# Moving the keys of the second cross-attention into the two RWKV scans, and summing the scan's last read-outs on TensorE

## Chip, cores and metric

One NeuronCore of a Trainium2 chip runs the whole program. The metric is device time in microseconds (us) of one launch.

## What is computed

Four layers follow each other on x, 4 sequences of 256 tokens by 256 channels (1024 tokens in all), with a context of the same shape:

```python
x = rwkv(x, ctx, L0)        # time mix with a scan over 256 steps, then a feed-forward
x = audio_attention(x, ctx) # 16 heads of 16
x = rwkv(x, ctx, L2)
x = xattn_block(x, ctx, ctx) # twice: 16 heads of 128, then a gelu MLP
```

The scan of the RWKV layer, per head (32 heads of 8 channels), and the part of the cross-attention that the change touches:

```python
def step(s, rkvw):
    r_t, k_t, v_t, w_t = rkvw
    a = k_t[:, :, :, None] * v_t[:, :, None, :]
    out = jnp.einsum('bhk,bhkd->bhd', r_t, u * a + s)
    return (a + w_t[:, :, :, None] * s, out)
...
m = jnp.mean(a4, axis=-1, keepdims=True)      # a4: the read-outs, 8 channels a head
var = jnp.mean((a4 - m) ** 2, axis=-1, keepdims=True)
...
qh = (layer_norm(x) @ wq + bq)
kh = (ctx @ wk + bk)       # depends on the context alone, in both cross-attentions
vh = (ctx @ wv + bv)
weights = softmax(qh kh^T / sqrt(128)); out = (weights @ vh) @ wo + bo
```

## The kernel before

The program writes each engine's instructions by hand, in order, with semaphores between them. Stages: RWKV 0, audio attention, RWKV 1, cross-attention 0 (16 heads, `a == 0`), cross-attention 1 (`a == 1`), MLP.

**The scan.** In `rwkv(li, ...)` the 256 steps of the recurrence are done by eight instructions on DVE, one for each k channel (`scan(k)`, L1484), over 128 partitions (sequence by head) and 8 x 256 elements. Round each there are a copy of its decay row by ACT (`scan_inputs(k)`, L1111 and L1112, which waits for the scan before it), the outer product of the next (`outer`, L1493), and the read-out (`readout`, L1501). The read-outs of k = 0 to 5 and a bonus term are added up in AS by POOL's accumulating DMAs (`sum_readouts`, L1870; one waits for the one before). The last two stay in MK[0] and MK[1].

**The tail of the scan.** AS, MK[0] and MK[1] lie in the scan's layout. SP turns each of them back with eight DMAs (`from_scan`, L457) into ATT, ATT6 and ATT7, 24 in all, and TensorE's `center` (L719) adds the three while it takes off the mean of each head, by three matmuls into each of four banks. Square, variance, logarithm and the output projection (L736, L573) follow. In RWKV 1 `bias_products` (L608) stands between the last key part and `center`.

**The keys of cross-attention 0** are made inside both scans. A key part is half a head: two f32 matmuls of 512 columns (`key_part`, L619; the profile has two records for each f32 matmul, so four for a part), a copy with bias by ACT (`key_out`, L1077) and a store to memory by SP (`store_keys`, L450). `KEY_STEPS` says how many parts follow each scan, KEYS_A = 16 in each layer, so 32 parts are 16 heads. TensorE waits for `read_out` of the step before, then for `k_staged` two parts back (two banks); ACT does the parts of step k-1 behind `scan_inputs(k+1)`. The weights of eight heads are loaded at once (L429). In the cross-attention the keys come back by `load_keys`, and ACT and POOL split them in two fp32r halves (L1250, L1907).

**The keys of cross-attention 1** are products inside it. The loop over pairs of heads (`attention_pairs`, `pair`) runs on every engine in eight slots a pair; `PROJ[a]` lists the projections of each slot, in which ("qk", odd) is half a head's keys: six fp32r matmuls of 512 columns (L853 to L855, `bank<-CTh,WQKh` and its two neighbours), a copy on ACT (L1262) and one on DVE (L1682). `PROLOGUE[1]` puts the keys of the first head before the first queries.

Of the kernel before, what the change touches and what calls it, by code (L numbers as in the profile page):

```python
# [5 lines left out]
F32 = mybir.dt.float32  # L6
F32R = mybir.dt.float32r
U8 = mybir.dt.uint8
ALU = mybir.AluOpType
# [3 lines left out]
P = 128  # L13
# [5 lines left out]
S = 8  # L19
# [24 lines left out]
KEYS_A = 16  # L44
SUMS = S - 2
KEY_STEPS = ((0, 0, 2, 3, 3, 3, 3, 2, 0), (2, 2, 2, 2, 2, 2, 2, 2, 0))


def build_program(nc, x_in, ctx_in, mask_in, prev_in, s0_in, const_in, wrk_in, vec_in, veca_in,
                  w1l_in, w3_in, wv_in, rows_in, bv_in, biasv_in, fc1_in, fc2_in, out):  # L50
    with ExitStack() as stack:
# [137 lines left out]
        KWR = AR[:, 14 * 2048 + 16:14 * 2048 + 16 + 2048].rearrange("p (n c d) -> p n c d", n=8, c=C)  # L189
        KRAW = KV1[:, 1, :].rearrange("p (r t) -> p r t", r=2)  # L190
        AS = XNT[:, :, :]
        ATT, ATT6, ATT7, SQ, SD, YT = (fm(i) for i in (9, 12, 10, 1, 11, 12))
# [6 lines left out]
        kd = nc.dram_tensor("keys_1", (H3, P, NTOK), F32, kind="Internal").ap()  # L199

        def key_parts(li, k):
# [20 lines left out]
        moved = {n: sem(f"moved_{n}") for n in ("w", "k", "v", "r", "sum", "late", "a0", "a1")}  # L222
        coef_ru, coef_rk, coef_sum, coef_ready, bonus_ready, scan_in, outer_dve, scanned, read_out, summed = (
            sem(n) for n in ("coef_ru", "coef_rk", "coef_sum", "coef_ready", "bonus_ready", "scan_in", "outer_dve",
                             "scanned", "read_out", "summed"))
# [15 lines left out]
        ld_kw, k_full, k_staged, kr_hi, kr_lo = (  # L241
            sem(n) for n in ("ld_kw", "k_full", "k_staged", "kr_hi", "kr_lo"))
# [91 lines left out]
        PROJ = [[[("v", 1)], [("v", 2)], [("qk", 4)], [("v", 3)], [("qk", 6)], [("qk", 8)], [("qk", 10)], [("v", 4)]],  # L334
                [[("v", 1), ("qk", 4)], [("v", 2), ("qk", 5)], [("v", 3), ("qk", 6)], [("qk", 7)], [("qk", 8)],
                 [("qk", 9)], [("qk", 10)], [("v", 4), ("qk", 11)]]]

        PROLOGUE = [[("v", 0), ("qk", 0), ("qk", 2)], [("qk", 1), ("qk", 3), ("v", 0), ("qk", 0), ("qk", 2)]]
        PLACE = {1: 0, 3: 1, 0: 2, 2: 3}

        def qk_count(a, I, n):

            if a == 0:
                return 4 * I + n // 2 + 1
            return 8 * I - 32 + (PLACE[n] if n in PLACE else n) + 1

        def slots(a, case):

            return [[x for x in PROJ[a][s] if case != "last" or not (x[0] == "qk" and x[1] >= 8 or x == ("v", 4))]
                    + ([("pb", s - 6)] if case == "last" and s >= 6 else [])  # L350
                    + ([("o", s - 3)] if case != "first" or s >= 3 else []) for s in range(8)]
# [9 lines left out]
        def products(a, case, s):  # L361

            if case == "prologue":
                at, before, line = 0, [None] * 4, PROLOGUE[a]
                todo = PROLOGUE[a]
            elif case == "end":
                at, before = len(PROLOGUE[a] + flat(a, "first") + flat(a, "last")), flat(a, "last")[-4:]
                line = todo = [("pb", 2), ("o", 5), ("pb", 3), ("o", 6), ("o", 7)]
            else:
                at = len(PROLOGUE[a]) + (0 if case == "first" else len(flat(a, "first")))  # L370
                before = ([None] + PROLOGUE[a])[-4:] if case == "first" else earlier(flat(a, "steady")[-4:])
# [5 lines left out]
        def wait_taken(eng, a, I, product):  # L377

            if product is not None:
# [3 lines left out]
                elif kind == "qk":  # L383
                    eng.wait_ge(qk_lo, 4 * I + n // 2 + 1 if a == 0 else 8 * I - 32 + n + 1)
# [18 lines left out]
        def _(sp):  # L403
# [24 lines left out]
            def load_key_weights(li):  # L428
                sp.dma_start(KWR.rearrange("p n c d -> p n (c d)"),  # L429
                             w3_in[8 * li:8 * li + 8, :, 1, :].rearrange("h p e -> p h e")).then_inc(ld_kw, 16)  # L430
# [4 lines left out]
            def rwkv_moves(li):  # L435
# [6 lines left out]
                load_key_weights(li)  # L442
# [1597 lines left out]
```

## Time and profile before

| | us |
|---|---|
| median of three runs (lowest, highest) | 1195.72 (1195.62, 1200.82) |
| the profiled execution's own time | 1199.92 |
| its span | 1198.1 |
| TensorE busy | 1084.7 (91% of the span) |
| VectorE busy | 858.5 (72%) |
| ScalarE busy | 680.1 (57%) |
| GpSimd busy | 345.8 (29%) |
| mean granted TensorE clock | 0.958 |

The span is from the first to the last instruction of that execution. A share of busy time is an average over stages that have different limits, so the stages are read apart: the two scans, their tails, and the two cross-attentions. The granted clock is a share of 2.4 GHz; 0.50 is 1.2 GHz.

### The profile page before, as it was taken

The page shows a single profiled execution, that of the slowest core. Times are in us where ns is not written, and L with a number is a line of the kernel's source. Part 1 is how long each engine was busy: PE and PEld are TensorE (multiplying, and loading weights), DVE is VectorE, ACT ScalarE, POOL GpSimd, SP SyncE. Part 2 cuts the span into 40 slices and gives each one's busy share as a digit, 9 for nine tenths or more (in the row PEclk, how much of TensorE's full clock was granted, in tenths as well). Part 3 has the DMA queues.
Part 4 walks back from the last instruction along what each step waited for, and adds up shares of the span by engine and source line. Part 5 has one row for each costly group of instructions (what it writes and reads, how often), then busy time and mean ns, then how long its engine had stood idle before and what let it go on. Part 6 is the DMA issues. An engine that isn't in the chain of part 4 may idle for free.

```text
span 1198.1 us, 20774 instructions
## 1 busy us (share of the span) xinstructions
PE 1084.7 (91%) x6624; PEld 840.3 (70%) x6624; DVE 858.5 (72%) x1858; ACT 680.1 (57%) x1630; POOL 345.8 (29%) x450
## 2 busy tenths in 40 slices
PE   6987788898879966988999999999999999999988
PEld 3444236655544432466999999997899999999868
DVE  6459937388763599486787777887777777777862
ACT  3454433476643424345777777775766666666761
POOL 1520000000005211011665555561433434334500
PEclk9998798999989987988999999999999999999989
DMA  6493970300023968630221222210100101010001
GB/s 227 56 121 70 223 163 0 115 2 1 2 80 38 137 185 193 158 100 24 88 72 55 68 69 67 70 27 15 36 23 27 31 26 35 22 61 5 6 1 36
DMA packets 52029, 81.86 MB, mean 68 GB/s; under 512 B 8962, under 2 KB 37124, under 8 KB 49796
## 3 DMA queue, kind: packets, MB, share of 16 engines
q1 hardware_dynamic: 50244, 68.54, 22.9%
q0 software_dynamic: 1728, 12.58, 5.2%
q8 instruction: 33, 0.54, 0.2%
q14 instruction: 24, 0.20, 0.1%
HBM read 44.40 MB, written 9.44 MB: 45 GB/s over the span
## 4 chain that ended last, share of the span: by engine, by line
PE 53%; DVE 2%; ACT 2%; SPq 1%; POOL 1%; issue 1%; DMA 0%; ACTq 0%
PE bank L853 15%; PE bank L855 14%; PE bank L854 14%; PE bank L923 5%; PE bank L573 2%; SPq L457 1%; PE bank L894 1%; PE bank L312 1%; PE bank L562 1%; POOL P L1926 0%; DVE XNT L288 0%; DVE AR L1484 0%; DMA AR<-AR 0%; PE bank L736 0%; ACT P L1286 0%
## 5 line engine op out<-in xcount | busy, mean ns | idle before, releaser
L1926 POOL TENSOR_TENSOR P<-P,RI 128x257 f32<-128x257 f32 x256 | 151.6, 614 | 231.6 <-DVE RI L1714 230.8
L1286 ACT ACTIVATE P<-bank,NM 128x257 f32<-128x257 f32 x256 | 119.3, 472 | 81.5 <-DVE NM L1703 79.4
L1708 DVE TENSOR_TENSOR PT3l<-bank,PT3h 128x512 fp32r<-128x512 f32 x128 | 87.0, 680 | 34.6 <-ACT PT3h L1276 34.6
L619 PE MATMUL bank<-CTF,AR 128*128 128x512 f32 x128 | 75.3, 749 | 38.5 <-ACT AR L1077 33.2
L562 PE MATMUL bank<-AR,WRK 128*128 128x512 f32 x208 | 98.0, 627 | 2.8 <-ACT AR L1103 2.8
L1703 DVE TENSOR_REDUCE NM<-bank 128x1 f32<-128x257 f32 x256 | 97.1, 417 | 3.6 <-PE bank L855 1.6
L1276 ACT CAST PT3h<-bank 128x512 fp32r<-128x512 f32 x128 | 75.8, 592 | 28.5 <-PE bank L923 28.5
L1696 DVE TENSOR_TENSOR X<-bank,X 128x512 f32<-128x512 f32 x128 | 86.9, 679 | 3.1 <-PE bank L894 3.1
L619 PEld LDWEIGHTS bank<-CTF,AR 128*128 128x128 f32 x128 | 29.6, 241 | 83.4 <-issue 83.4
L1849 POOL TENSOR_TENSOR AR<-AR 128x512 f32<-128x512 f32 x8 | 8.1, 1036 | 262.0 <-ACT AR L1064 262.0
L562 PEld LDWEIGHTS bank<-AR,WRK 128*128 128x128 f32 x208 | 41.9, 204 | 55.4 <-issue 54.3
L853 PE MATMUL bank<-PT3h,V3h 128*128 128x256 f32 x256 | 79.8, 312 | 0.0
L923 PE MATMUL bank<-CONST,P 128*128 128x128 f32 x512 | 77.3, 273 | 1.7 <-POOL P L1926 1.6
L853 PE MATMUL bank<-WVh,CTh 128*128 128x256 f32 x256 | 72.5, 283 | 2.9 <-DVE AR L1584 2.0
L1484 DVE TENSOR_TENSOR_SCAN AR<-AR,EPSC 128x2048 f32<-128x2048 f32 x16 | 71.7, 4484 | 3.0 <-ACT AR L1112 1.8
L853 PE MATMUL bank<-K3h,Q3h 128*128 128x258 f32 x256 | 72.5, 283 | 1.0 <-ACT P L1286 1.0
L853 PE MATMUL bank<-WOh,C3h 128*128 128x256 f32 x256 | 73.3, 286 | 0.0
L855 PE MATMUL bank<-K3h,Q3l 128*128 128x258 f32 x256 | 72.4, 283 | 0.0
L855 PE MATMUL bank<-WVh,CTl 128*128 128x256 f32 x256 | 72.3, 282 | 0.0
L854 PE MATMUL bank<-WVl,CTh 128*128 128x256 f32 x256 | 72.3, 282 | 0.0
L1690 DVE TENSOR_TENSOR V3l<-bank,V3h 128x512 fp32r<-128x512 f32 x64 | 44.2, 691 | 39.2 <-ACT V3h L1271 39.1
L854 PE MATMUL bank<-K3l,Q3h 128*128 128x258 f32 x256 | 72.1, 282 | 0.0
(208 smaller groups left out, 3265.7 us busy)
## 6 DMA issues: line engine op xcount, KB each, us to landing
AR<-AR SPq DMA_DIRECT2D x96, 128.0 KB, 5.5
XNT<-AR POOLq DMA_DIRECT2D x12, 1024.0 KB, 7.0
keys<-AR SPq DMA_DIRECT2D x32, 256.0 KB, 3.5
WQK<-in_w SPq DMA_DIRECT2D x32, 256.0 KB, 2.6
KV<-keys SPq DMA_DIRECT2D x16, 512.0 KB, 3.3
KV<-in_w SPq DMA_DIRECT2D x2, 2048.0 KB, 8.2
WV<-in_wv SPq DMA_DIRECT2D x16, 256.0 KB, 2.6
WO<-in_w SPq DMA_DIRECT2D x32, 128.0 KB, 2.0
```

What stands on the lines that cost most here:

```text
L562: last = nc.tensor.matmul(banks[bank][:, :], w[:, col + stride * c + P * m:col + stride * c + P * m + P], rhs[:, 4 * c + 2 * hf:4 * c + 2 ...
L619: last = nc.tensor.matmul(banks[1 + n % 2][:, :], KWR[:, h % 8, c, :], CTF[:, c, hf * HALF:(hf + 1) * HALF], start=(c == 0), stop=(c == C ...
L853: nc.tensor.matmul(out_, lh, rh, start=first, stop=False)
L854: nc.tensor.matmul(out_, lh, rl, start=False, stop=False)
L855: return nc.tensor.matmul(out_, ll, rh, start=False, stop=last)
L923: last = nc.tensor.transpose(banks[2][:, ss * T + tt * P:ss * T + (tt + 1) * P], P3[:, s % 2, tt, ss * P:(ss + 1) * P], IDENT)
L1276: nc.scalar.copy(PT3h[:, s % 2, :, :], banks[2][:, :].rearrange("p (s t) -> p s t", s=2)).then_inc(pt3_hi, 1)
L1286: nc.scalar.activation(P3[:, s % 2, tt, 0:T + 1], banks[tt][:, 0:T + 1], ACT.Exp, bias=NM3[:, s % 2, tt:tt + 1], accum_out=RS3[:, s % 2, t ...
L1696: nc.vector.tensor_tensor(X[:, v, :], banks[bank][:, :].rearrange("p (m d) -> p m d", m=2), X[:, v, :], ALU.add).then_inc(o_added, 1)
L1703: nc.vector.tensor_reduce(NM3[:, s % 2, tt:tt + 1], banks[tt][:, 0:T + 1], AX_X, ALU.max, negate=True).then_inc(s3_max, 1)
L1708: nc.vector.tensor_tensor(PT3l[:, s % 2, :, :], banks[2][:, :].rearrange("p (s t) -> p s t", s=2), PT3h[:, s % 2, :, :].bitcast(F32), ALU. ...
L1926: nc.gpsimd.tensor_tensor(P3[:, s % 2, tt, 0:T + 1], P3[:, s % 2, tt, 0:T + 1], RI3[:, s % 2, tt:tt + 1].to_broadcast([P, T + 1]), ALU.mul ...
```

## The change

`KEYS_A` becomes 32: each scan now makes the key parts of 16 heads, so that 64 parts cover both cross-attentions, and cross-attention 1 reads its keys from memory as cross-attention 0 does. `PROJ` and `PROLOGUE` lose their second entries, and `qk_count`, the waits, `take_high`, `take_low`, `keys_high`, `keys_low`, `qk_high`, `qk_low` and SP's `pair_loads` lose their cases for `a`. Weights for the parts come in four groups of four heads for each scan, in two buffers. TensorE's wait for `read_out` before the parts of a step is gone. In the tail TensorE adds AS, MK[0] and MK[1] by identity matmuls, ACT and DVE copy the sum to AS, and SP turns only that back, with eight DMAs, behind all key stores.

```diff
-KEYS_A = 16
+KEYS_A = 32
-KEY_STEPS = ((0, 0, 2, 3, 3, 3, 3, 2, 0), (2, 2, 2, 2, 2, 2, 2, 2, 0))
+KEY_STEPS = ((2, 0, 5, 5, 5, 5, 5, 5), (2, 4, 5, 5, 5, 4, 4, 3))
...
-        PROLOGUE = [[("v", 0), ("qk", 0), ("qk", 2)], [("qk", 1), ("qk", 3), ("v", 0), ("qk", 0), ("qk", 2)]]
+        PROLOGUE = [("v", 0), ("qk", 0), ("qk", 2)]
...
         @block.sync
+                        if n % 8 == 7 and n // 8 + 2 < 4 * (li + 1):
+                            load_key_weights(n // 8 + 2)
...
-                for k in range(S - 2):
+                for k in range(S):
                     store_keys(key_parts(li, k))
-                sp.wait_ge(summed, 16 * SUMS * (li + 1))
-                sp.wait_ge(outer_dve, 8 * (li + 1))
-                sp.wait_ge(scan_in, 16 * (li + 1))
-                from_scan(AS, ATT, lambda b: moved["sum"])
-                sp.wait_ge(read_out, 8 * li + 7)
-                from_scan(MK[0], ATT6, lambda b: moved["late"])
-                store_keys(key_parts(li, S - 2))
-                sp.wait_ge(read_out, 8 * li + 8)
-                from_scan(MK[1], ATT7, lambda b: moved[f"a{b // 2}"])
-                store_keys(key_parts(li, S - 1))
-                store_keys(key_parts(li, S))
+                sp.wait_ge(att_out, 4 * (li + 1))
+                from_scan(AS, ATT, lambda b: moved[f"a{b // 2}"])
...
         @block.tensor
+                def add_rows_up(src, first, last):
+                    for q in range(4):
+                        done = nc.tensor.matmul(banks[4 + q][:, :], IDENT, src[:, 2 * q:2 * q + 2, :], start=first,
+                                                stop=last, skip_group_check=True)
+                    return done
...
-                    else:
-                        pe.wait_ge(read_out, 8 * li + k)
...
                 if li == 1:
                     bias_products(1, 7)
...
+                if li == 1:
+                    pe.wait_ge(waux_out, 2)
+                pe.wait_ge(summed, 16 * SUMS * (li + 1))
+                add_rows_up(AS, True, False)
+                pe.wait_ge(read_out, 8 * li + S - 1)
+                add_rows_up(MK[0], False, False)
+                pe.wait_ge(read_out, 8 * li + S)
+                add_rows_up(MK[1], False, True).then_inc(totalled, 1)
+                pe.wait_ge(att_out, 4 * (li + 1))
+                for q in QUARTERS:
+                    c, hf = q // 2, q % 2
+                    if c == 0:
+                        pe.wait_ge(moved[f"a{hf}"], 64 * (li + 1))
+                    nc.tensor.matmul(banks[4 + q][:, :], CENTER, ATT[:, 4 * c + 2 * hf:4 * c + 2 * hf + 2, :],
+                                     start=True, stop=True).then_inc(centered, 1)
...
         @block.scalar
+                for k in range(S):
                     if k + 1 < S:
                         scan_inputs(k + 1)
...
+                    keys_out(k)
                 if li == 1:
                     bias_rows(1, 7)
-                keys_out(S)
+                for q in range(2):
+                    act.wait_ge(totalled, li + 1)
+                    nc.scalar.copy(AS[:, 2 * q:2 * q + 2, :],
+                                   banks[4 + q][:, :].rearrange("p (b t) -> p b t", b=2)).then_inc(att_out, 1)
...
         @block.vector
+                for q in (2, 3):
+                    dve.wait_ge(totalled, li + 1)
+                    nc.vector.tensor_copy(AS[:, 2 * q:2 * q + 2, :],
+                                          banks[4 + q][:, :].rearrange("p (b t) -> p b t", b=2)).then_inc(att_out, 1)
```

TensorE in RWKV 1, from the first `bias_products` on, before (L619 is a key part's matmul, L695 the bonus coefficients, L719 `center`, L736 the variance; a row's count is of instructions, each of them two records in the profile):

```order
L608 MATMUL bank<-KV,W1L 32x256 x16
L619 MATMUL bank<-CTF,AR 128x512 x4
L695 MATMUL bank<-AR,CONST 128x256 x8
L619 MATMUL bank<-CTF,AR 128x512 x28
L608 MATMUL bank<-KV,W1L 32x256 x16
L719 MATMUL bank<-AR,CONST 128x512 x12
L736 MATMUL bank<-AR,CONST 128x512 x4
```

and the same place now:

```order
L595 MATMUL bank<-KV,W1L 32x256 x16
L606 MATMUL bank<-CTF,AR 128x512 x4
L687 MATMUL bank<-AR,CONST 128x256 x8
L606 MATMUL bank<-CTF,AR 128x512 x60
L595 MATMUL bank<-KV,W1L 32x256 x16
L672 MATMUL bank<-XNT,CONST 128x512 x4
L672 MATMUL bank<-AR,CONST 128x512 x8
L717 MATMUL bank<-AR,CONST 128x512 x4
L724 MATMUL bank<-AR,CONST 128x512 x4
```

The 28 later matmuls of key parts are now 60, and twelve identity matmuls (L672) stand ahead of `center`, which has four (L717) in place of twelve.

SP in the first scan, before (`keys` is the memory of the keys, `AR<-in_w` the load of key weights, L457 `from_scan`):

```order
L429 DMA AR<-in_w 128x8x256
L450 DMA keys<-AR 128x512 x11
L457 DMA AR<-XNT 128x1x256 x8
L457 DMA AR<-AR 128x1x256 x8
L450 DMA keys<-AR 128x512 x3
L457 DMA AR<-AR 128x1x256 x8
L450 DMA keys<-AR 128x512 x2
```

and now:

```order
L423 DMA AR<-in_w 128x4x256 x2
L445 DMA keys<-AR 128x512 x8
L423 DMA AR<-in_w 128x4x256
L445 DMA keys<-AR 128x512 x8
L423 DMA AR<-in_w 128x4x256
L445 DMA keys<-AR 128x512 x16
L454 DMA AR<-XNT 128x1x256 x8
```

All 32 stores now stand ahead of the eight turning DMAs, and sixteen turning DMAs are gone.

## Rows read from the trace of the kernel before

**Rows 1.** The page: TensorE's busy time, and its granted clock in 40 slices.
```profile
PE 1084.7 (91%) x6624; PEld 840.3 (70%) x6624; DVE 858.5 (72%) x1858; ACT 680.1 (57%) x1630; POOL 345.8 (29%) x450
...
PEclk9998798999989987988999999999999999999989
```

**Rows 2.** Windows (stretch, us, busy of PE, PEld, DVE, ACT, POOL, clock, DMA): cross-attentions.
```profile
598.54:789.55 191.01, 191.01 (x1490) 183.35 (x1490) 154.47 (x397) 143.44 (x415) 109.57 (x150) 1.00 0.21 63
877.19:1101.58 224.39, 224.39 (x1634) 210.61 (x1633) 172.75 (x421) 147.07 (x414) 89.03 (x126) 1.00 0.11 31
569.71:826.01 256.30, 255.27 (x1958) 240.94 (x1957) 206.67 (x540) 189.78 (x550) 144.74 (x198) 1.00 0.20 61
844.20:1141.42 297.22, 296.53 (x2135) 274.63 (x2134) 229.41 (x569) 196.26 (x552) 124.81 (x173) 1.00 0.10 27
```

**Rows 3.** Lines, shapes apart, 877.19 to 1101.58: one of three groups of keys' matmuls.
```profile
L853 PE MATMUL bank<-CTh,WQKh 128*128 128x512 f32 x48 | 19.9, 415 | 0.0
```

**Rows 4.** Timeline (start, us), TensorE, between the cross-attentions: the second turning of rows.
```profile
832.45 1.03 PE L312 MATMUL bank<-CONST,XNT 128*128 128x128 f32 x8
```

**Rows 5.** Windows of the two scans, first scan to last read-out.
```profile
77.53:156.66 79.13, 57.74 (x147) 29.97 (x146) 76.43 (x30) 37.13 (x59) 7.14 (x8) 0.85 0.63 143
410.26:487.72 77.46, 54.98 (x129) 23.92 (x128) 76.45 (x30) 29.28 (x43) 8.41 (x8) 0.85 0.77 185
```

**Rows 6.** One line each: the scans, and the read-outs.
```profile
L1484 DVE TENSOR_TENSOR_SCAN AR<-AR,EPSC x16: 4482/4484/4485, 77.5 to 480.9; 128x2048 f32<-128x2048 f32 x16
...
L1501 DVE TENSOR_TENSOR AR<-AR x14: 2282/2283/2307, 98.1 to 485.4; 128x2048 f32<-128x2048 f32 x14
```

**Rows 7.** Timeline, TensorE: bursts of key parts in both scans.
```profile
111.50 5.37 PE L619 MATMUL bank<-CTF,AR 128*128 128x512 f32 x8 [4.87 <-issue]
120.72 6.14 PE L619 MATMUL bank<-CTF,AR 128*128 128x512 f32 x8 [3.86 <-ACT AR L1077]
...
148.00 10.54 PE L619 MATMUL bank<-CTF,AR 128*128 128x512 f32 x24 [3.71 <-ACT AR L1077]
...
479.06 7.10 PE L619 MATMUL bank<-CTF,AR 128*128 128x512 f32 x16 [3.73 <-ACT AR L1077]
```

**Rows 8.** Timeline, ACT: key parts behind the last decay copy of the second scan.
```profile
478.23 1.26 ACT L1077 ACTIVATE AR<-bank,VECA 128x512 f32<-128x512 f32 x2
```

**Rows 9.** Timeline, TensorE and ACT: both tails, up to the last `center`.
```profile
175.03 1.99 PE L719 MATMUL bank<-AR,CONST 128*128 128x512 f32 x4 [1.53 <-DMA AR<-AR]
...
486.09 7.09 PE L608 MATMUL bank<-KV,W1L 128*32 128x256 f32 x32
493.12 8.85 PE L719 MATMUL bank<-AR,CONST 128*128 128x512 f32 x20
501.15 0.60 ACT L1070 ACTIVATE AR<-bank 128x512 f32<-128x512 f32 x1 [6.05 <-PE bank L719]
502.24 1.98 PE L719 MATMUL bank<-AR,CONST 128*128 128x512 f32 x4 [0.27 <-DMA AR<-AR]
```

**Rows 10.** Timeline, SP: the last eight turning DMAs of each tail.
```profile
165.42 6.49 SPq L457 DMA_DIRECT2D AR<-AR  x8
...
493.28 5.96 SPq L457 DMA_DIRECT2D AR<-AR  x8
```

**Rows 11.** Windows of key bursts and of gaps between them.
```profile
118.90:125.70 6.80, 4.98 (x6) 2.19 (x7) 6.71 (x3) 2.25 (x3) 0.85 (x1) 0.50 0.80 167
144.10:148.00 3.90, 0.20 (x2) 0.03 (x1) 3.87 (x3) 2.72 (x4) 0.00 (x0) 1.00 1.14 231
```

**Rows 12.** Issues, 119 to 150.5: queues' packets, MB and share of 16 engines, then issues.
```profile
q0 software_dynamic: 576, 4.19, 66.0%
q1 hardware_dynamic: 1440, 2.62, 22.2%
XNT<-AR POOLq DMA_DIRECT2D x4, 1024.0 KB, 7.1
keys<-AR SPq DMA_DIRECT2D x10, 256.0 KB, 3.5
```

More of the change, by code:

```diff
@@ L221, in build_program @@
             sem(n) for n in ("proj_ready", "proj_out", "decay_e", "gate_th", "g_ready"))
[L222 to L223 removed]
+        moved = {n: sem(f"moved_{n}") for n in ("w", "k", "v", "r", "a0", "a1")}
+        coef_ru, coef_rk, coef_sum, coef_ready, bonus_ready, scan_in, outer_dve, scanned, read_out, summed, totalled, att_out = (
             sem(n) for n in ("coef_ru", "coef_rk", "coef_sum", "coef_ready", "bonus_ready", "scan_in", "outer_dve",
[L225 removed]
+                             "scanned", "read_out", "summed", "totalled", "att_out"))
         centered, squared, gvar, glog, ginv, gate_offset, gscaled, y_ready, wo_ready = (
@@ L618, in key_part @@
                 for c in range(C):
-                    last = nc.tensor.matmul(banks[1 + n % 2][:, :], KWR[:, h % 8, c, :], CTF[:, c, hf * HALF:(hf + 1) * HALF],
+                    last = nc.tensor.matmul(banks[1 + n % 2][:, :], KWR[:, h // 4 % 2, h % 4, c, :], CTF[:, c, hf * HALF:(hf + 1) * HALF],
                                             start=(c == 0), stop=(c == C - 1))
@@ L710, in rwkv @@
                     bias_products(1, 7)
-                def center(rows_, first, last):
-                    for q in QUARTERS:
-                        c, hf = q // 2, q % 2
-                        if last and c == 0:
-                            pe.wait_ge(moved[f"a{hf}"], 64 * (li + 1))
-                        if first and q == 3 and li == 1:
-                            pe.wait_ge(waux_out, 2)
-                        done = nc.tensor.matmul(banks[4 + q][:, :], CENTER, rows_[:, 4 * c + 2 * hf:4 * c + 2 * hf + 2, :],
-                                                start=first, stop=last, skip_group_check=True)
-                        if last:
-                            done.then_inc(centered, 1)
-                pe.wait_ge(moved["sum"], 128 * (li + 1))
-                center(ATT, True, False)
-                pe.wait_ge(moved["late"], 128 * (li + 1))
-                center(ATT6, False, False)
-                for n in key_parts(li, S):
-                    key_part(n)
-                center(ATT7, False, True)
+                if li == 1:
[13 more added lines that the diff above has]
+                                     start=True, stop=True).then_inc(centered, 1)
                 pe.wait_ge(k_staged, KEYS_A * (li + 1))
@@ L1931, in pair @@
                 final = isinstance(I, int) and I == 15
-                parts = 1 if a == 0 and case != "last" else 2
                 for s in range(8):
                     scale(I, s)
-                    if a == 0 and s in (1, 2):
+                    if s in (1, 2):
                         keys_low(2 * I + 1, 1, s - 1)
-                    if a == 0 and s in (5, 6) and case != "last":
+                    if s in (5, 6) and not final:
                         keys_low(2 * I + 2, 0, s - 5)
                     if s == 0 and not final:
-                        qk_low(2 * I + 2, 0, parts)
+                        qk_low(2 * I + 2, 0)
                     if s == 4 and not final:
-                        qk_low(2 * I + 3, 1, parts)
+                        qk_low(2 * I + 3, 1)
                     if s % 4 == 1:
@@ L1955, in _ @@
             keys_low(0, 0, 1)
-            qk_low(1, 1, 1)
+            qk_low(1, 1)
             for a in range(2):
```

176 lines of the change are left out of this document (74 added, 102 removed).

## The prediction
> **What bounds the kernel now.** I read the page first: TensorE is busy for 1084.7 us of 1198.1, and its granted clock dips in the slices of the RWKV layers but hardly in the last 20 [rows 1]. A share over the span says nothing about one stage, so I then took windows. I cut the cross-attentions where DVE inverts the sums of the first slot of a pair (L1714, which recurs once a pair). Six inner pairs take 191.01 us in cross-attention 0 and 224.39 us in cross-attention 1, TensorE is busy for all of both and at full clock, while DVE, ACT and POOL have time left [rows 2]. So TensorE's own work bounds both, and what distinguishes the second is the keys' matmuls [rows 3].
>
> In the scans it is the other way round. DVE is busy for 76.4 of 79.1 us and 76.5 of 77.5 us, TensorE for about 55 [rows 5]. One step is a scan of 4.48 us and an outer product and a read-out of 2.28 us each, of which each starts a little before the last has ended [rows 6]; the bursts of key parts that follow them, one a step, start (148.00 - 120.72) / 3 = 9.09 us apart [rows 7], and that is the step. Keys made there look free. Behind the last read-out, the tail runs in series: turning DMAs, then `center` [rows 9, 10]. Nothing else is running then, so what is queued ahead of `center` costs its full length.
>
> **Removed from cross-attention 1.** From the first pair's cut to the end of the last product it lasts 297.22 us, cross-attention 0 lasts 256.30 us [rows 2]. After the change both have the same list of products and the same loads, so I take the difference: 40.92 us. The count agrees: (224.39 - 191.01) / (3 x 48) = 0.232 us for a matmul of 512 columns [rows 2, 3], and 24 of them in an inner pair make 5.56 us. The splits go from DVE and ACT in cross-attention 1 to ACT and POOL, as in cross-attention 0, where POOL is busy for 144.74 of 256.30 us [rows 2]: hidden. Twelve more of the keys' matmuls, 2.8 us, go from between the cross-attentions, where they stand ahead of the second turning of rows at 832.45 [rows 4]. The rows are ready a little before, so I take 2.3 us, between 0 (the layer norm sets it) and 2.8. Together **-43.2 us**, bounds -40 and -44.
>
> **Added to the scans.** Per scan 16 parts. A part is two f32 matmuls, four records: 24 records in 10.54 us are 1.72 us a part at full clock (0.43 us a record after the first) [rows 7]; the same half head costs 6 x 0.232 = 1.39 us in the cross-attention. So TensorE does more work in all, and the gain must come from DVE's shadow. Five parts are 8.6 us, under the step of 9.09: they just fit, if the clock is full.
>
> *Scan 0.* The first two parts move up front. The next group waits for the audio keys, as before, and starts at 111.50, where two parts take 5.37 us, partly at half clock [rows 7]. From there the other 28 parts run without a gap, since two parts are always ahead in the banks while ACT copies decay rows: 116.9 + 28 x 1.72 = 164.9. DVE is through earlier, at 156.7 plus about 2 for one scan that waits for ACT behind five key copies: a cost that disappears behind TensorE. Then twelve identity matmuls, 24 records x 0.43 = 10.3 [rows 9]; all twelve wait, as the parts stand ahead of them. Then two copies each by ACT and DVE, 0.60 a copy plus a handover, 1.4 [rows 9]. Then eight DMAs: from their first issue to the last `center` it was 175.03 - 165.42 = 9.6 [rows 9, 10]. Sum: 164.9 + 10.3 + 1.4 + 9.6 = 186.2 against 175.03: **+11.2 us**.
>
> *Scan 1.* ACT reaches the group of the last two steps at 478.23 and TensorE resumes at 479.06 [rows 7, 8]. Of its seven parts two are ready by then, five remain: 479.06 + 8.6 = 487.6, about the end of the last read-out. But the bias products follow, 7.1, and a bank copy of 0.4, to 495.1; then 10.3, 1.4 and 502.24 - 493.28 = 9.0 [rows 9, 10]: 515.8 against 502.24, **+13.6 us**. Before, that wait was filled by turning the earlier read-outs.
>
> The two tails cost +24.8 us. Sixteen turning DMAs a tail go from SP: their only reader was `center`, and the eight left now start after the sum, so nothing is returned for them beyond what is counted. SP's stores and weight loads wait for copies and have nothing due behind them until the tail; by then the last store is out. The DVE work on gate offsets starts after the copies but ends in the shadow of the DMAs.
>
> **Sum:** -43.2 + 11.2 + 13.6 = -18.4 us on the profiled execution's 1199.92, so 1181.5. The median of the runs was 1195.72, 4.2 lower; **1177** there, which is my forecast. Bounds: tails between +16 (the early dip gone, a gapless hand-over) and +34 (below), attention -40 to -44: 1168 to 1190 about. A measurement can tell about 0.5%, 6 us, from no change.
>
> **The clock, weighed.** After 3.86 us idle the burst at 120.72 ran largely at 0.50, that is 1.2 GHz [rows 7, 11]; the gap from 144.10 to 148.00 was as long and the clock stayed at 1.00 [rows 11]. Idleness was there before each dip, but not each gap brought one. Now the gaps are at most 9.09 - 4 x 1.72 = 2.2 us. I take the full clock for all parts after the first two. The Trainium skill, "TensorE: Matmul & The Clock Gate", section "The HAM clock gate (the "warmup" mystery)", says that the throttled state is the default and that activity releases it; by it, the denser work would hold the clock, but the two parts moved up front, alone after a gap, and the start of each tail would be the exposed places, and the sum would be 2 to 4 us worse, 1179 to 1181. The trace bears it out only in part, by those two windows.
>
> **Rivals.**
> *Smaller gain: half clock comes back in the bursts of scan 1.* Steps with four parts leave gaps, and the dips of before came in bursts after gaps [rows 7, 11]. A dip at the last group adds up to 3.4 us to the tail, one at the identity sums as much again: tails +34, time 1187. For it: mean clock was 0.85 in both scans [rows 5]. Against: less idleness. Chance 0.13.
>
> *Slower: the parts never get the full clock.* At half, a part is 2 x 1.72 = 3.43 us, five are 17.2 against a step of 9.09. TensorE then sets the scans: scan 0 would have its last part at 111.5 + 30 x 3.43 = 214, 49 us later, scan 1 a similar amount, so 1177 + 98 = 1275. It decides the sign from the point where a part averages 1.72 + 18.4 / 56 = 2.05 us, which is a fifth of the time at half. Before, the scans were at a mean of 0.85 but with TensorE idle for a quarter of them [rows 5]. Chance 0.07, at 1200 to 1275.
>
> *DMA contention.* POOL's accumulating DMAs land in 7.1 us each; in the 31.5 us from 119 to 150.5 four of them took 66.0% of the engines' time, 5.2 us each, and SP's ten stores 22.2%, 0.7 us each [rows 12]. A step will now ask for 5.2 + 5 x 0.7 = 8.7 of its 9.09 us. If an accumulation took 10.6 from issue to issue, the five from 111 would end at 164, just when TensorE is free: hidden. At 12, 171: 6 us lost in each scan, time 1189. The Trainium skill, "DMA: Bandwidth & Descriptors", section "Issuing engines are not separate DMA queues", says that DMAs of all queues run on the same 16 engines and interleave. By that rule the stores stretch the accumulations by up to their own time, 3.5 us a step, to 10.6; whether they do so is open, since the rows have at most three stores a step. Chance 0.08.
>
> *Larger gain.* ACT now copies the second decay row before the audio values, on which DVE waited, and TensorE may come to its parts sooner and at full clock: tails +16, time 1168. Chance 0.14.
>
> *It does not do what it says.* If the keys came back too late or POOL fell behind, cross-attention 1 would keep its length and the tails would be pure loss, 1195.7 + 25 = 1220. Cross-attention 0 runs on the same path with TensorE always busy [rows 2]. Chance 0.02.
>
> **How the numbers follow.** The forecast has 0.56. The range 1167 to 1190 takes it, the larger gain and most of the clock and DMA cases, some 0.84. Faster by over 0.5% (under 1189.7): 0.56 + 0.14 + 0.11 + 0.05 = 0.86. Slower by over 0.5%: 0.07 + 0.02, less a little of the former near zero: 0.07. The rest, 0.07, is no change.
>
> **What would show it.** Right: inner pairs of cross-attention 1 take 31.8 us; 12 keys' matmuls less ahead of the second turning; parts 1.72 us apart from the third on; key parts end near 165 in scan 0 and eight us ahead of the identity sums in scan 1; from the last read-out to the last `center` 27 to 28 us in both, against 18.4 and 14.5 now. Wrong: windows of half clock inside the bursts, scans over 9.09 us apart after the fourth, a read-out that waits for `summed`, a TensorE gap in cross-attention 1 ended by a split of keys on POOL.

## The result, and the profile after

The change takes 1192.09 us (median of 20 runs, 1188.86 to 1198.72) where the kernel before takes 1198.66 beside it on the same chip (20 runs): a ratio of 0.9946, 95% interval 0.9931 to 0.9961, so 6.6 us faster. I had forecast 18.4 us less and a range from 1167 to 1190. The sign was right; the size was not, and the time lies outside the range. The three runs that I started from had a median 3 us below that of the 20, which include them; the rest of the miss is in the kernel. The profiled executions took 1199.92 us before and 1195.84 after, which is 3.8 above the median: they differ by 4.1 us, not 6.6, so the traces show some 2.5 us more of loss than the medians.

The page of the kernel after, to set beside [rows 1]:

```profile
PE 1089.6 (91%) x6576; PEld 825.6 (69%) x6576; DVE 835.4 (70%) x1830; ACT 699.6 (59%) x1666; POOL 374.6 (31%) x482
...
PEclk9999998999998999999999999999989999999989
```

I cut the program where [rows 2] cut it. Windows of the kernel after (columns as there): both scans from the first scan to about the last read-out, the six inner pairs of each cross-attention, and all from the first pair's cut to the end.

```profile
77.37:166.00 88.63, 75.60 (x198) 37.41 (x197) 76.44 (x29) 45.69 (x73) 7.15 (x8) 0.94 0.70 177
429.50:513.00 83.50, 72.21 (x193) 32.24 (x192) 75.90 (x29) 40.31 (x59) 9.13 (x8) 1.00 0.88 230
636.00:827.00 191.00, 191.00 (x1490) 183.34 (x1490) 153.80 (x397) 143.89 (x415) 109.73 (x150) 1.00 0.18 58
909.30:1100.30 191.00, 191.00 (x1490) 183.34 (x1489) 153.80 (x398) 143.88 (x415) 109.72 (x150) 1.00 0.18 59
607.20:1194.00 586.80, 574.34 (x4285) 538.06 (x4283) 443.08 (x1137) 419.44 (x1163) 297.33 (x403) 0.99 0.15 50
```

The two cross-attentions now take the same time to a hundredth. From the first cut to the end it was 1198.1 - 569.71 = 628.4 us and is 586.8: 41.6 us are gained. Everything ahead of the first cut has become 607.2 - 569.7 = 37.5 us longer, where the prediction had 24.8. That is where 12.7 us of the expected gain went in these two traces, and the windows of the scans show it: 88.6 and 83.5 us, while DVE is busy for the same 76 us as before.

TensorE in the first scan and its tail (timeline: start, length, engine, line, operation, count of records, idle before and its releaser; L606 is a key part, L672 the identity sums, L717 `center`, L724 the variance):

```profile
111.34 22.71 PE L606 MATMUL bank<-CTF,AR 128*128 128x512 f32 x48 [4.83 <-ACT AR L1024]
136.69 8.82 PE L606 MATMUL bank<-CTF,AR 128*128 128x512 f32 x20 [2.64 <-ACT AR L1060]
146.16 7.11 PE L606 MATMUL bank<-CTF,AR 128*128 128x512 f32 x16 [0.64 <-ACT AR L1060]
155.43 17.38 PE L606 MATMUL bank<-CTF,AR 128*128 128x512 f32 x36 [2.16 <-ACT AR L1060]
172.65 3.60 PE L672 MATMUL bank<-XNT,CONST 128*128 128x512 f32 x8
176.08 7.03 PE L672 MATMUL bank<-AR,CONST 128*128 128x512 f32 x16
189.93 5.51 PE L717 MATMUL bank<-AR,CONST 128*128 128x512 f32 x8 [6.82 <-DMA AR<-XNT]
195.28 3.60 PE L724 MATMUL bank<-AR,CONST 128*128 128x512 f32 x8
```

The parts start at 111.34, as predicted from 111.50, but they come in four bursts, with gaps that end when ACT copies a part (L1060), and are through at 172.65 instead of 164.9. The last burst also began at a granted clock of 0.58 (its window stands with those of the tail below). ACT, in turn, waited there (timeline of ACT, the three copies from which TensorE's gaps come, and one of scan 1; L1094 and L1095 are a scan's state and decay copies):

```profile
135.86 1.27 ACT L1060 ACTIVATE AR<-bank,VECA 128x512 f32<-128x512 f32 x2 [2.64 <-DMA keys<-AR]
...
145.32 0.69 ACT L1060 ACTIVATE AR<-bank,VECA 128x512 f32<-128x512 f32 x1 [0.64 <-DMA keys<-AR]
...
154.59 0.69 ACT L1060 ACTIVATE AR<-bank,VECA 128x512 f32<-128x512 f32 x1 [4.04 <-DMA keys<-AR]
155.18 0.19 ACT L1094 COPY AR<-S 128x8 f32<-128x8 f32 x1
155.26 1.89 ACT L1095 COPY AR<-AR 128x2040 f32<-128x2040 f32 x1
...
489.26 0.69 ACT L1060 ACTIVATE AR<-bank,VECA 128x512 f32<-128x512 f32 x1 [2.89 <-DMA keys<-AR]
```

A key part is copied to one of four staging buffers, and the copy waits until the store of the part four before it has landed. The row at 155.26 shows the second victim: the next decay row stands behind that copy in ACT's order, so DVE's scan waits too (timeline of DVE; L1463 is the scan, L1480 the read-out):

```profile
157.29 4.48 DVE L1463 TENSOR_TENSOR_SCAN AR<-AR,EPSC 128x2048 f32<-128x2048 f32 x1 [3.47 <-ACT AR L1095]
...
492.95 2.29 DVE L1480 TENSOR_TENSOR AR<-AR 128x2048 f32<-128x2048 f32 x1 [2.79 <-DMA XNT<-AR]
```

In the second scan the read-out also waits for the accumulation that still reads its buffer: 0.29, 2.79 and 2.55 us before the last ones, and the two steps that are longer than in the kernel before (9.48 and 11.98 us against 9.09) are those of the first two of these waits. The cause of both is seen in the issues, from 119 to 160, to set beside [rows 12] (queues, then issues with their median time to landing):

```profile
q0 software_dynamic: 576, 4.19, 49.8%
q1 hardware_dynamic: 3818, 6.05, 44.4%
issues: line engine op xcount, KB each, median us to landing
keys<-AR SPq DMA_DIRECT2D x20, 256.0 KB, 6.7
XNT<-AR POOLq DMA_DIRECT2D x3, 1024.0 KB, 10.3
AR<-in_w SPq DMA_DIRECT2D x2, 512.0 KB, 6.1
```

A store landed in 3.5 us and now takes 6.7; an accumulation took 7.1 and now takes 10.3, more than a step of 9.09. Four buffers last for 4 x 1.72 = 6.9 us of key parts, and the copy itself takes 0.69 of them: 6.2 us are left for a store that lands in 6.7 us and waits for its turn in the queue. The stretch also holds two loads of key weights, which the prediction's 8.7 us of DMA work a step left out.

### The profile page after: what moved, and what is told of

The parts are those of the page before. It is cut to its first block, busy times and chain, and to the rows that moved or that the text cites. A ratio compares the mean times of both kernels' runs of the same rounds, so it can differ in the third digit from the quotient of the medians.

```text
span 1194.0 us, 20705 instructions
## 1 busy us (share of the span) xinstructions
PE 1089.6 (91%) x6576; PEld 825.6 (69%) x6576; DVE 835.4 (70%) x1830; ACT 699.6 (59%) x1666; POOL 374.6 (31%) x482
## 4 chain that ended last, share of the span: by engine, by line
PE 52%; DVE 3%; DMA 3%; ACT 2%; POOL 1%; issue 0%; SPq 0%; ACTq 0%; DVEq 0%; POOLq 0%
PE bank L841 14%; PE bank L843 13%; PE bank L842 13%; PE bank L906 5%; DMA XNT<-AR 2%; PE bank L560 2%; PE bank L672 1%; PE bank L881 1%; PE bank L606 1%; PE bank L549 1%; PE bank L595 1%; DVE XNT L288 1%; PE bank L717 1%; POOL P L1900 0%; DVE AR L1463 0%
## 5 line engine op out<-in xcount | busy, mean ns | idle before, releaser
L1266 ACT ACTIVATE P<-bank,NM 128x257 f32<-128x257 f32 x256 | 119.5, 473 | 78.3 <-DVE NM L1677 75.7
L606 PE MATMUL bank<-CTF,AR 128*128 128x512 f32 x256 | 118.2, 618 | 24.3 <-ACT AR L1060 15.2
L606 PEld LDWEIGHTS bank<-CTF,AR 128*128 128x128 f32 x256 | 49.2, 196 | 91.8 <-issue 84.1
L1881 POOL TENSOR_TENSOR K3l<-KV,K3h 128x512 fp32r<-128x512 f32 x64 | 76.7, 1199 | 48.7 <-ACT K3h L1235 47.6
L841 PE MATMUL bank<-PT3h,V3h 128*128 128x256 f32 x256 | 82.2, 321 | 0.0
L1060 ACT ACTIVATE AR<-bank,VECA 128x512 f32<-128x512 f32 x64 | 43.2, 686 | 62.9 <-PE bank L606 47.3
L1463 DVE TENSOR_TENSOR_SCAN AR<-AR,EPSC 128x2048 f32<-128x2048 f32 x16 | 71.7, 4484 | 11.0 <-ACT AR L1095 9.6
```

The source lines that it names most:

```text
L606: last = nc.tensor.matmul(banks[1 + n % 2][:, :], KWR[:, h // 4 % 2, h % 4, c, :], CTF[:, c, hf * HALF:(hf + 1) * HALF], start=(c == 0), s ...
L841: nc.tensor.matmul(out_, lh, rh, start=first, stop=False)
L1266: nc.scalar.activation(P3[:, s % 2, tt, 0:T + 1], banks[tt][:, 0:T + 1], ACT.Exp, bias=NM3[:, s % 2, tt:tt + 1], accum_out=RS3[:, s % 2, t ...
L1881: nc.gpsimd.tensor_tensor(K3l[:, par, 2 * hf:2 * hf + 2, 0:T], KRAW[:, par, hf * HALF:(hf + 1) * HALF].rearrange("p (b t) -> p b t", b=2), ...
```

## The experiments

Two theories for the missing 12.7 us. **D**: the DMA engines; accumulations and stores stretch each other, which holds up staging and read-outs. **T**: TensorE and ACT; the parts themselves and the order of ACT's copies set the pace. Times are compared by the ratio to the kernel before on the same chip; 0.001 is 1.2 us. "Scan steps" are distances between starts of DVE's scans.

### A quarter of each store

```diff
-sp.dma_start(kd[n // 2, :, (n % 2) * HALF:(n % 2 + 1) * HALF], KST[:, n % 4, :]
+sp.dma_start(kd[n // 2, :, (n % 2) * 128:(n % 2 + 1) * 128], KST[:, n % 4, 0:128]
```

> The changed kernel, but each key part stores only its first 128 of 512 columns, and the cross-attentions read those four times over: same instructions, same waits, same bytes read later, a quarter of the bytes written in the scans (left out: three quarters of the keys). Theory D (the stores take the 16 DMA engines from POOL's accumulating DMAs and come back late for the four staging buffers): steps of the scans fall back to 9.09 us where no bonus is added, accumulations land in about 7 us in place of 8.7, the last key part of the first scan ends near 165 in place of 172.6, and the kernel gains about 12 us on the changed one, near 1180 where the kernel before has 1198.7. Theory T (TensorE's parts, its clock or the hand-over between TensorE and ACT set the scans): nothing changes, about 1192.

Measured: 1184.44 us, ratio 0.9879 (0.9863 to 0.9896), 8 us below the change. In the stretch from 119 to 160 accumulations landed in 7.5 us, stores in 3.3. All steps of scan 1 behind the bonus were 9.09 and its parts were through 78.3 us after the scan's start (81.7 in the change, 77.3 predicted); in scan 0 they ended at 166.8. This is theory D, though by 8 us and not the 12 expected, and ACT still waited twice for a store, 4.0 us in all.

### A quarter of each accumulation

The mirror image: stores whole, accumulations cut.

```diff
-nc.gpsimd.dma_start(AS, src, accum_op=ALU.add).then_inc(summed, 16)
+nc.gpsimd.dma_start(AS[:, 0:2, :], src[:, 0:2, :], accum_op=ALU.add).then_inc(summed, 16)
```

> The change with accumulating DMAs of 128 x 512 in place of 128 x 2048 (three quarters of the read-outs k = 1 to 5 and of the bonus are left out of the sum), stores whole. If it is the sharing of the 16 DMA engines that holds up scans and staging, this takes away three quarters of the larger part (5.2 of 8.7 us a step): no wait of ACT for a store, no wait for a sum, time 1184 as with quarter stores, or less. If stores are late for a reason of their own (their latency, four buffers), ACT goes on waiting for them and the time is above 1188.

Measured: 1184.52 us, ratio 0.9877 (0.9848 to 0.9906). TensorE in its first scan, and the stores from 119 to 160:

```profile
110.63 53.92 PE L606 MATMUL bank<-CTF,AR 128*128 128x512 f32 x120 [4.83 <-ACT AR L1024]
164.38 3.60 PE L672 MATMUL bank<-XNT,CONST 128*128 128x512 f32 x8
```

```profile
keys<-AR SPq DMA_DIRECT2D x23, 256.0 KB, 2.2
```

This is the prediction's step as it was written: 30 parts in one burst without a gap, ended at 164.4 (164.9 predicted), no scan wait beyond the two early ones. The stores are whole here, in the same queue and the same four buffers, and land in 2.2 us. So neither the stores alone nor SP's queue stopped the staging, but stores that shared the engines with accumulations of 1 MB. The weight loads were whole in both runs, so they alone do not stop it either; how much they add to the load was not tested. The Trainium skill, "DMA: Bandwidth & Descriptors", section "Issuing engines are not separate DMA queues", says that DMAs of all issuing engines interleave on the same 16 engines, and these two runs agree with it from both sides (either partner cut gives back 8 us).

### The kernel before, each part stored twice

```diff
+                        sp.dma_start(kd[H3 + n // 2, :, (n % 2) * HALF:(n % 2 + 1) * HALF], KST[:, n % 4, :]
+                                     ).then_inc(k_stored[n % 4], 16)
```

> The kernel before, each key part stored twice (the second copy is never read): the number of stores in a scan of the changed kernel, with TensorE's and ACT's work of the kernel before. Theory D: accumulations land in 8 us or more in place of 7.0, some read-outs or key copies wait for DMAs, and the kernel is 5 to 12 us slower than before, part of it from turning DMAs that queue on SP behind more stores (1.5 us a tail). Theory T: within 3 us of before, that queueing alone.

Measured: 1207.63 us, ratio 1.0073 (1.0056 to 1.0090). The issues of its first scan, in the stretch of [rows 12]:

```profile
keys<-AR SPq DMA_DIRECT2D x20, 256.0 KB, 5.5
XNT<-AR POOLq DMA_DIRECT2D x3, 1024.0 KB, 9.7
```

The accumulations are stretched here as well, from 7.1 to 9.7 us, yet all steps behind the bonus stay at 9.09: with two or three parts a step four buffers are more than a step's worth, and a read-out waits only for the accumulation of two steps before. The 9 us that it costs lie in the tails (from the first scan to the variance 6.0 and 3.8 us more than before, with the scans' steps unchanged), where ACT waits for stores that stand behind turning DMAs, 12.6 us at the longest (9.9 in the kernel before). So here the contention costs the scans nothing while neither buffers nor step are used up; the change used up both.

### Half the matmuls of a key part

```diff
-                for c in range(C):
-                    last = nc.tensor.matmul(banks[1 + n % 2][:, :], KWR[:, h // 4 % 2, h % 4, c, :], ...,
-                                            start=(c == 0), stop=(c == C - 1))
+                last = nc.tensor.matmul(banks[1 + n % 2][:, :], KWR[:, h // 4 % 2, h % 4, 0, :], ..., start=True, stop=True)
```

> The changed kernel, but a key part is one matmul in place of two (left out: the second half of the channels in all keys). TensorE's key work in the scans halves, the DMAs are as they were. Theory T: the steps fall to 9.09 us and the parts end with the last read-out, about 20 us less than the changed kernel, near 1172. Theory D: the steps stay as long as they are (ACT still waits for stores, read-outs for accumulations), only the stretch of parts behind the last read-out of the first scan shrinks, about 7 us less, near 1185.

Measured: 1176.01 us, ratio 0.9812 (0.9775 to 0.9850), 16 us below the change, between the two expectations. Parts ended at 161.9 and 496.7, but ACT now waited 23.5 us for stores (15.6 in the change), and the last three steps of scan 0 took 9.5, 9.6 and 10.9 us, two of scan 1 took 9.4 and 10.4. If TensorE had been the only bound, half its work would have ended scan 0 with DVE, near 158; it moved the wait to the DMAs. Half the matmuls were not half the time either: with more gaps the mean granted clock from the first part to the last of scan 0 was 0.85, against 0.94 in the change. So both bounds lie close together in scan 0: with the accumulations cut the parts end at 164.4, with TensorE relieved at 161.9, and with both at work at 172.6, later than under either. That they take turns is my reading of this; it would be why T explains part of it as well.

### The new tail alone

The kernel before with the identity sums, copies and eight turning DMAs of the change (its `add_rows_up`, `totalled` and `att_out` lines, as shown in the change).

> The kernel before with the new tail alone: 16 key parts a scan as before, then identity sums, four copies, eight turning DMAs. By the sum of the prediction: first tail 158.4 + 10.3 + 1.4 + 9.6 = 179.7 against 175.0, second 493.6 + 10.3 + 1.4 + 9.0 = 514.3 against 502.2, together 17 us slower than the kernel before, near 1215. If the tail was priced too low, more than that; if the new tail is as short as the old one, no difference.

Measured: 1216.58 us, ratio 1.0155 (1.0138 to 1.0172), 18.3 us slower. The working of the prediction's tails, which gives 17, holds: what had been turned in the shadow of the last steps is now in series.

### The change with the old tail

The converse: 32 parts a scan, but 24 turning DMAs with key stores between them, and no identity sums.

```diff
-                for k in range(S):
+                for k in range(S - 2):
                     store_keys(key_parts(li, k))
-                sp.wait_ge(att_out, 4 * (li + 1))
-                from_scan(AS, ATT, lambda b: moved[f"a{b // 2}"])
+                sp.wait_ge(summed, 16 * SUMS * (li + 1))
...
+                from_scan(AS, ATT, lambda b: moved["sum"])
...
```

> The change with the tail of before: 32 key parts in each scan and cross-attention 1 reading keys from memory, but 24 turning DMAs, key stores between them, and no identity sums. If the tail's price is the same beside more key parts as alone (18.3 us measured), the time is 1192 - 18 = 1174. If the old tail needed a queue free of stores (the stores of the last two groups wait behind turning DMAs that wait for sums and read-outs, staging fills and TensorE stops), part of it comes back: 1180 to 1190.

Measured: 1194.92 us, ratio 0.9959 (0.9934 to 0.9984): no gain on the change, and above both expectations. The waits of ACT for stores, of this kernel:

```profile
ACT AR L1067 <- DMA keys<-AR: 42.7, 10, 18.9
```

So the parts do not add up. With few parts the old tail is 18.3 us better; with many it blocks SP's queue ahead of the last stores (parts ended at 181.3 and 526.0) and gives all of it back. The new tail costs about as much as the free queue brings.

### Eight staging buffers in scan 1

```diff
+        KST2 = slot(2).rearrange("p (n t) -> p n t", n=4)
...
-                nc.scalar.activation(KST[:, n % 4, :], banks[1 + n % 2][:, :], ACT.Identity,
+                nc.scalar.activation(stage(n)[0], banks[1 + n % 2][:, :], ACT.Identity,
```

> The change with eight staging buffers in place of four in scan 1 (scan 0 as it was). If ACT's waits for stores (4 of 7.9 us in scan 1) are what stretches scan 1, they go and keys end up to 4.5 us earlier there: 1187.5 to 1189. If the waits are only the place where a slower DVE or TensorE shows, scan 1 keeps its length: 1192.

Measured: 1193.22 us, ratio 0.9947 (0.9922 to 0.9972), the same as the change. In scan 1 no copy of ACT waited for a store any more, and the parts were through 79.4 us after the scan's start instead of 81.7; DVE's waits for accumulations were 2.9 us in place of 5.6. The 2.3 us in the trace are too few for the runs to tell. More buffers take away the waits for stores, but not those for accumulations, which kept two steps at 9.5 and 10.4 us.

### Accumulating on POOL instead of by DMA

```diff
-nc.gpsimd.dma_start(AS, src, accum_op=ALU.add).then_inc(summed, 16)
+nc.gpsimd.tensor_tensor(AS, AS, src, ALU.add).then_inc(summed, 1)
```

> The change with the six additions into AS done by POOL itself (one add of 128 x 2048) in place of accumulating DMAs; stores and weight loads stay. POOL's add of 128 x 512 took 1.18 us in the projections, so about 4.7 us each, six in a scan, under a step of 9.09. DMA theory (accumulations and stores stretch each other and fill the staging buffers): stores land in 3 us, no scan waits for a sum, scan 1 has steps of 9.09, time 8 us or more below the change, about 1184 or less. Rival (the steps are stretched by TensorE and ACT alone): steps stay at 9.5 to 12.5, time as the change, 1192. Second rival (POOL's adds slow DVE's scans and read-outs): scan instructions above 4.48 us and time above 1192.

> The kernel before with the same additions on POOL. Its scans have steps of 9.09 set by DVE and TensorE waits for no store, so DMA theory and rival both expect no gain beyond the last sum's landing in the tail (up to 2 us): 1196 to 1198. If POOL's adds slow DVE, scans become longer than 4.48 us and the kernel slower, by what the adds overlap.

Measured: 1231.98 us (ratio 1.0279, 1.0237 to 1.0320) with the change and 1248.38 (1.0410, 1.0370 to 1.0451) on the kernel before. My expectation failed and the second rival held. DVE and POOL in the first scan of the changed kernel with these adds:

```profile
132.54 8.78 DVE L1463 TENSOR_TENSOR_SCAN AR<-AR,EPSC 128x2048 f32<-128x2048 f32 x1
...
145.93 8.77 DVE L1463 TENSOR_TENSOR_SCAN AR<-AR,EPSC 128x2048 f32<-128x2048 f32 x1
```

```profile
132.53 4.50 POOL L1844 TENSOR_TENSOR XNT<-XNT,AR 128x2048 f32<-128x2048 f32 x1 [4.42 <-DVE AR L1480]
145.92 4.50 POOL L1844 TENSOR_TENSOR XNT<-XNT,AR 128x2048 f32<-128x2048 f32 x1 [8.88 <-DVE AR L1480]
```

The step is 13.4 us: a scan that takes 4.48 alone takes 8.78 beside the add.

### Read-outs turned on two queues

From the above: keep all parts in the scans, turn read-outs as they come, and keep the longest wait, that for the sum, out of the stores' queue. The identity sums and the copies go, and `center` adds the three read-outs as in the kernel before.

```diff
+TURN = ((24, 29), (27, 32))
...
+                a, b = (KEYS_A * li + n for n in TURN[li])
+                store_keys(range(KEYS_A * li, a))
+                sp.wait_ge(scan_in, 16 * (li + 1))
+                sp.wait_ge(read_out, 8 * li + 7)
+                from_scan(sp, MK[0], ATT6, lambda b: moved["late"])
+                store_keys(range(a, b))
+                sp.wait_ge(read_out, 8 * li + 8)
+                from_scan(sp, MK[1], ATT7, lambda b: moved[f"a{b // 2}"])
+                store_keys(range(b, KEYS_A * (li + 1)))
...
                 sum_readouts(li)
+                pool.wait_ge(summed, 16 * SUMS * (li + 1))
+                pool.wait_ge(outer_dve, 8 * (li + 1))
+                from_scan(nc.gpsimd, AS, ATT, lambda b: moved["sum"])
```

> The change with the keys as they are, but the read-outs turned back as in the kernel before and on two queues: POOL turns the sum of the first six as soon as it is complete, SP turns the last but one read-out after the 24th key store (27th in scan 1) and the last one after the 29th (32nd), TensorE's centre adds the three. No identity sums, no copies. Theory (the old tail with the new keys gained nothing because key stores stood behind turning DMAs that wait for sums): key parts end near 172 and 511 as in the change, the last read-out is turned about 9 us after it ends, so the variance starts 1.8 us behind a centre at about 178 and 524, 15 us a tail earlier than in the change: 1192 - 30 = 1162, with bounds 1160 and 1175. Rival (turning DMAs beside stores and accumulations delay both, since the DMA engines are the limit): key parts end 5 or more us later in each scan, time 1175 to 1190.

Measured: 1178.72 us, ratio 0.9838 (0.9810 to 0.9867): 13 us below the change, and faster than both kernels, but not the 1162 that the theory gave: the rival's range has it, and in scan 0 its other mark too, key parts that end 6 us later. SP and TensorE in its first tail (L401 turning, L452 stores, L612 key parts, L711 `center`, L728 the variance):

```profile
149.88 9.30 SPq L452 DMA_DIRECT2D keys<-AR  x5
159.68 9.72 SPq L401 DMA_DIRECT2D AR<-AR  x8
169.44 4.63 SPq L452 DMA_DIRECT2D keys<-AR  x5
174.12 5.80 SPq L401 DMA_DIRECT2D AR<-AR  x8
```

```profile
158.16 10.58 PE L612 MATMUL bank<-CTF,AR 128*128 128x512 f32 x24 [2.17 <-ACT AR L1064]
173.86 5.16 PE L612 MATMUL bank<-CTF,AR 128*128 128x512 f32 x8 [5.12 <-ACT AR L1064]
178.85 10.46 PE L711 MATMUL bank<-AR,CONST 128*128 128x512 f32 x24
189.15 3.60 PE L728 MATMUL bank<-AR,CONST 128*128 128x512 f32 x8
```

Eight turning DMAs hold the queue for 9.7 us, TensorE stops for 5.1 behind full buffers, and the parts end at 178.9. The variance still starts 6.1 us sooner than in the change, since the identity sums, the copies and the turning behind them are gone; in RWKV 1 it starts 7.5 us sooner, counted from the first scan.

### Two ways to take the rest

The same with eight staging buffers in scan 1, and the same with all three turnings on POOL and SP's queue for stores alone.

```diff
-                from_scan(sp, MK[0], ATT6, lambda b: moved["late"])
-                from_scan(sp, MK[1], ATT7, lambda b: moved[f"a{b // 2}"])
...
+                from_scan(nc.gpsimd, MK[0], ATT6, lambda b: moved["late"])
+                pool.wait_ge(read_out, 8 * li + 8)
+                from_scan(nc.gpsimd, MK[1], ATT7, lambda b: moved[f"a{b // 2}"])
```

> The same with eight staging buffers in scan 1. In the change alone eight buffers moved nothing that the runs could tell. Here stores wait behind eight turning DMAs of SP (some 6 us, about as long as four parts), so with four buffers TensorE may stop once: up to 3 us faster than with four, or the same.

> All three turnings issued by POOL, behind its last addition, and SP's queue with stores alone. With SP turning the last two, ACT waited 33.8 us for stores and key parts ended at 178.9 and 503.1; POOL issued its eight turning DMAs in 4.3 us. Theory (what was left there was the queue, not the DMA engines): key parts end near 172.6 again in scan 0, the centre follows at once, the variance starts at 172.6 + 10.4 + 1.8 = 184.8 in place of 189.15; scan 1 the same or 2 us better. Time 1178.7 - 5 = 1174. Rival (the DMA engines themselves are full there): stores land as late as before and the time stays at 1178 or rises.

Measured: 1178.36 us (0.9828, 0.9800 to 0.9855) and 1179.44 (0.9821, 0.9793 to 0.9850); neither differs from the version above. With the turnings on POOL the rival held: parts ended at 180.3 in scan 0 although no turning stood in SP's queue, and stores landed in a median of 6.0 us over the program, against 4.9. POOL issues sixteen turning DMAs within some 9 us, and ACT then waits for store after store. This points to the DMA engines, and not a queue, as what is left in that tail; no run takes load off them there.

## Why the prediction was right and wrong

**Cross-attention, right.** 31.8 us for an inner pair as predicted, -41.6 us to the end of the program against -43.2 predicted. POOL's splits stayed hidden.

**The tails' series, right.** The new tail alone costs 18.3 us in the kernel before. In the change the way from the last part to the variance is 195.28 - 172.65 = 22.6 and 542.48 - 511.2 = 31.3 us; the prediction's terms, with the 1.8 us of the last `center` [rows 9], give 23.1 and 30.0.

**"From there the other 28 parts run without a gap", wrong.** This is the step that failed. I counted banks ahead of the copy and forgot the buffers behind it. Stores were costed by their share of the engines and called work with "nothing due behind them until the tail", but the store of part n has the copy of part n+4 due behind it. The parts ended 172.6 - 164.9 = 7.7 us late in scan 0: three gaps of TensorE, 2.64 + 0.64 + 2.16 = 5.4 us, and 1.8 us of lower clock behind the last of them (below) are most of it.

In scan 1 the term that failed is its twin, "479.06 + 8.6 = 487.6": it took steps of 9.09 us for granted. The parts ended (511.2 - 429.5) - 77.3 = 4.4 us late, of which 3.3 us are two longer steps, each with a read-out that waited for an accumulation, and 1.0 us is the first step (14.85 us in place of 13.86).

Together these are 12.1 of the 12.7 us that are missing. With accumulations cut to a quarter 0 and 1.1 of them are left, and the runs give back 8 us.

**The rival on DMA contention, right in its mechanism and wrong in its threshold and chance.** It had accumulations stretched by the stores' own 3.5 us to 10.6; 10.3 was measured. That it is so close is in part luck, since the 7.1 us that it starts from were taken beside two or three stores a step. But it let them end at 164, "just when TensorE is free", and gave a cost from 12 us on. It looked for the damage at the read-out alone. That is where it came in scan 1. In scan 0 it was the staging, and it goes on through ACT: a late copy delays the decay row, that delays DVE's scan, and the next group of parts starts later. I gave this rival 0.08; a load on the engines of 8.7 of 9.09 us, with twice the stores, stood in my own text and deserved the largest chance after the forecast.

**The clock, wrong for one burst and for the tails.** The prediction took the full clock for all parts after the first two. Behind the longest wait of ACT, where TensorE had been idle for 2.16 us, the last burst of scan 0 began at 0.58. In the tails `center` runs after 6.8 us without work. Windows of TensorE: the start of that burst, the sums, and `center`:

```profile
155.43:159.50 4.07, 4.07 (x6) 0.58 0.44 168
...
172.65:183.10 10.45, 10.45 (x25) 1.00 0.13 50
...
189.93:193.20 3.27, 3.27 (x4) 0.50 0.57 112
```

The burst's 36 records took 17.38 us, where 0.59 + 35 x 0.43 = 15.6 would have been full clock: 1.8 us. In `center` the clock was at 0.50, that is 1.2 GHz, and its eight records took 5.51 us, and 6.46 in the second tail, where the eight of the variance right behind took 3.60: 1.9 and 2.9 us. The prediction expected 2 to 4 us in all by the rule that it cites from the Trainium skill, "TensorE: Matmul & The Clock Gate", section "The HAM clock gate (the "warmup" mystery)", and expected them at the start of each tail. The trace agrees with the rule, in that the clock fell after pauses, but not with the place: the identity sums, which follow the parts at once, ran at 1.00, and the clock was low behind the turning DMAs. It hardly shows in the sum of the tail because two errors cancel: in scan 0 the turning itself was quicker than the 9.6 us taken from [rows 9, 10], and `center` began 5.5 us after the first issue. In `center` of the version with turned read-outs, which follows the parts at once, 24 records take 10.46 us: full clock.

**The base.** The absolute forecast also carried the median of three runs, 1195.72, where 20 runs gave 1198.66. Against that base the same -18.4 us would have been about 1180.

The 1.1 us in scan 1 that remain with small accumulations are the first step, 14.85 us there too: DVE waits 0.7 us for a bonus product of ACT, whose own input came 1.3 us later in the step than before. Open: why it came later, and how the 8 us that the runs give back relate to the 10.8 us that the trace shows up to the two variances (7.4 and 3.4); single profiled executions differ by as much.

## What to carry to other kernels

For each transfer that is added to a loop, ask which instruction waits for it to land, count the buffers between as time (here four parts of 1.72 us), and compare that with the landing time under the new load, not the old one: here each of two streams that share the engines stretched by nearly the other's own time (stores by 4.5 us beside accumulations of 5.2, accumulations by 3.2 beside stores of 3.5). Work that fits a shadow by its busy time may still not fit by its latency.

When one part of a change looks like a pure loss (the new tail, 18.3 us alone), test it with the other part before taking it out: here it paid for a queue that the other part had filled. The further 13 us came with the turning of the sum moved to another queue, the last two turnings placed between stores, and no identity sums; the runs do not separate these.

## What the runs showed of the hardware

DVE's scan beside a POOL add waited for nearly all of it: 4.48 us became 8.78 beside an add of 4.50, with two operands from SBUF on both. In the same run an outer product beside an add took 6.42 us in place of 2.28. The Trainium skill, "GPSIMD Engine Reference", section "8. Key points", says that GpSimd shares its SBUF interfaces with VectorE and names instructions with two SBUF inputs among those that contend; the trace agrees, and shows how much it is here: nearly the add's whole length. POOL was busy for 31% of the span in the changed kernel, and still had no time to lend while DVE sets the pace.

A store of 256 KB landed in 2.2 us beside accumulations of 256 KB, in 3.5 us beside those of 1 MB with the stores of before, in 5.5 with each of these made twice, and in 6.7 us with the stores and weight loads of the change: three times as long with the same size, queue and issuing engine.
